# Attention and quantized feed-forward on 8 cores: scores through Wq Wk^T, values first, other statistics

**Profile.** How to read it: one execution, slowest core, us unless ns; L and a number is a source line. 1 busy time by engine, 2 the same in 40 slices (tenths; PEclk the granted TensorE clock), 3 DMA queues, 4 the chain that set the end, 5 groups by cost and what they waited for, 6 DMA issues and landing times.

```text
span 564.4 us, 6448 instructions; the slowest of 8 cores (548.6 to 564.4 us)
## 1 busy us (share of the span) xinstructions
PE 419.6 (74%) x1970; PEld 195.8 (35%) x2008; DVE 249.5 (44%) x425; ACT 171.8 (30%) x321; POOL 83.4 (15%) x48
## 2 busy tenths in 40 slices
PE   0259963999699999957987997978877776564444
PEld 0124432444344444423433443433423333232111
DVE  3433457443433334224344534554536545465420
ACT  4640039400200000023254244433534335343220
POOL 5000000000000000001111313132213313133311
PEclk9999995899799999978788887887869988888776
DMA  7999815100000000211020220221012210222001
GB/s 175 210 214 168 209 38 149 39 1 0 1 0 2 1 0 1 71 78 37 0 76 0 76 74 1 75 75 66 33 53 74 75 45 31 74 74 75 38 37 39
DMA packets 11457, 35.12 MB, mean 62 GB/s; under 512 B 896, under 2 KB 896, under 8 KB 11424
## 3 DMA queue, kind: packets, MB, share of 16 engines
q1 hardware_dynamic: 6336, 23.07, 12.0%
q0 software_dynamic: 5088, 11.63, 10.7%
HBM read 31.56 MB, written 8.39 MB: 71 GB/s over the span
## 4 chain that ended last, share of the span: by engine, by line
PE 56%; DVE 16%; issue 8%; DMA 8%; ACT 8%; another core or an unknown queue 1%; DVEq 1%; POOL 1%; ACTq 0%; POOLq 0%
PE psF L239 27%; PE psF L322 12%; PE psF L290 10%; DMA wk_sb<-wk 8%; PE psF L258 6%; DVE x L442 3%; DVE st L374 3%; DVE t L421 2%; DVE st L379 2%; DVE st L396 1%; DVE st L425 1%; ACT xqf L527 1%; ACT xqT L493 1%; DVE st L349 1%; ACT AT_sb L519 1%
## 5 line engine op out<-in xcount | busy, mean ns | idle before, releaser
L290 PE MATMUL psF<-wqt_sb,xqT 128*128 128x512 bf16 x246 | 80.0, 495 | 48.2 <-ACT xqT L493 28.9
L322 PE MATMUL psF<-Vt,AT_sb 128*128 128x512 bf16 x263 | 70.6, 425 | 18.2 <-DVE t L421 14.3
L258 PE MATMUL psF<-KT,QT 128*128 128x512 bf16 (+3 forms) x317 | 69.1, 378 | 1.1 <-DVE Vt L341 0.9
L239 PE MATMUL psF<-xnT,wq_sb 128*128 128x512 bf16 x249 | 60.5, 404 | 6.5 <-DMA wq_sb<-wq 5.8
L290 PEld LDWEIGHTS psF<-wqt_sb,xqT 128*128 128x128 bf16 x256 | 29.8, 120 | 93.2 <-issue 88.2
L205 POOL TENSOR_TENSOR outf<-t,x1b 128x1024 f32<-128x1024 f32 x16 | 37.6, 2351 | 154.6 <-DVE t L421 154.6
L239 PE MATMUL psF<-xnT,wk_sb 128*128 128x512 bf16 x251 | 55.6, 379 | 1.5 <-DMA wk_sb<-wk 1.2
L239 PE MATMUL psF<-wv_sb,xnT 128*128 128x512 bf16 x252 | 55.7, 379 | 0.2
L212 POOL TENSOR_TENSOR x1b<-x,bb_sb 128x1024 f32<-128x1024 f32 x16 | 37.6, 2350 | 95.9 <-DVE x L442 95.9
L503 ACT ACTIVATE A_sb<-psF,st 128x1024 bf16<-128x1024 f32 (+7 forms) x16 | 14.9, 932 | 108.8 <-DVE st L408 108.8
L322 PEld LDWEIGHTS psF<-Vt,AT_sb 128*128 128x128 bf16 x272 | 27.7, 106 | 55.6 <-issue 45.0
(11 more groups left out here) (65 smaller groups left out, 376.0 us busy)
## 6 DMA issues: line engine op xcount, KB each, us to landing
xr<-x SPq DMA_DIRECT2D x16, 512.0 KB, 4.0
y<-outf SPq DMA_DIRECT2D x16, 512.0 KB, 2.9
xbuf<-x SPq DMA_DIRECT2D x12, 512.0 KB, 6.3
xbuf<-x POOLq DMA_DIRECT2D x4, 512.0 KB, 7.5
wq_sb<-wq POOLq DMA_DIRECT2D x1, 2048.0 KB, 29.5
wk_sb<-wk POOLq DMA_DIRECT2D x1, 2048.0 KB, 45.3
wv_sb<-wv POOLq DMA_DIRECT2D x1, 2048.0 KB, 56.8
wqt_sb<-wqt POOLq DMA_DIRECT2D x1, 2048.0 KB, 61.6
```

The lines of the kernel that those rows point to most:

```text
L239: ins = te.matmul(psQ(g % NQB), lhsT, rhs, start=(kc == 0), stop=(kc == KC - 1))
L258: ins = te.matmul(score_ap(b, n), lhsT, KT[:, kc * S + b * 512: kc * S + b * 512 + n], start=(kc == 0), stop=(kc == KC - 1))
L290: ins = te.matmul(psMM[:, sl * 512:(sl + 1) * 512], xqT[j % 2][:, kc * 128:(kc + 1) * 128], wqt[:, kc * D + sl * 512: kc * D + (sl + 1) * ...
L322: ins = te.matmul(psMM[:, sl * 512:(sl + 1) * 512], AT_sb[:, jj * 128:(jj + 1) * 128], Vt[:, jj * D + sl * 512: jj * D + (sl + 1) * 512], ...
```

**Timings so far.**

| | before |
|---|---|
| time, median of 3 runs | 566.01 us (565.99 to 566.89) |
| profiled execution, its own time | 566.28 us |
| its span, slowest core | 564.4 us |
| busy: TensorE, VectorE, ScalarE, GpSimd | 419.6, 249.5, 171.8, 83.4 us |
| TensorE busy in 0 to 30, 30 to 50, 50 to 80, 80 to 110 us | 4.04, 15.48, 28.52, 16.41 us |
| TensorE busy in 110 to 140, 140 to 170, 170 to 200 us | 29.84, 25.32, 29.84 us |
| granted TensorE clock in 80 to 110, 110 to 140 us | 0.72, 1.00 |
| first matmul of the scores | 234.8 us |

**Reference program.**

```
# per sequence: x [2048, 1024]; Wq, Wk, Wv [1024, 1024]; weight_q [1024, 1024] int8
h  = layernorm(x)                         # (x - mean) / sqrt(var + 1e-5)
Q, K, V = h @ Wq, h @ Wk, h @ Wv
scores = where(causal, Q @ K.T / sqrt(1024), -inf)
x  = x + softmax(scores) @ V
h  = layernorm(x)
s  = maximum(amax(abs(h), -1), 1e-6) / 127
xq = clip(round(h / s), -128, 127)
x  = x + (xq @ weight_q.T) * s * weight_scale + bias
```

**Patch.**

- The host passes Wq and Wk transposed. M = Wq Wk^T is computed on the core (16 blocks), then QT = (h M)^T (32 blocks); the scores are QT against xnT. The 32 blocks of K are gone.
- Order on TensorE: values (32 blocks; the first six with their contraction in the order in which the quarters of Wv land, then two blocks for each tile behind the next tile's transposes), M, then QT.
- Statistics by bn_stats and bn_aggr on VectorE, which normalizes too; ScalarE only does the reciprocal root, and copies the value blocks out of PSUM.
- Weights are loaded in quarters on GpSimd's queue (Wv, then Wq and Wk by turns; wqt once the values are done), x on SyncE's queue into six buffers (was four), tile 4 and on behind the third quarter of Wv. Scale, bias, mask and the first two residual tiles are loaded without waiting for the projections.

```diff
-BATCHES = {3: [0], 11: [1], 15: [2, 3]}
+NV = 2 * NT
+NM = 2 * KC
+NQ = 4 * KC
+N_GROUPS = NV + NM + NQ
+NX = 6
...
+    groups = [("v", t, sl) for t in range(NT) for sl in range(2)]
+    groups += [("m", ac, sl) for ac in range(KC) for sl in range(2)]
+    groups += [("q", c, b4) for b4 in range(4) for c in range(KC)]
...
+        if kind == "m":
+            return (wqTs[:, kc * D + c * 128: kc * D + (c + 1) * 128],
+                    wkTs[:, kc * D + b4 * 512: kc * D + (b4 + 1) * 512])
+        return (Wm[:, kc * D + c * 128: kc * D + (c + 1) * 128],
+                xnT[:, kc * S + b4 * 512: kc * S + (b4 + 1) * 512])
...
         def sync_program(sy):
+            sy.dma_start(ident[:], ident_h).then_inc(sem["d_ident"], 16)
+            for t in range(NT):
+                if t == 4:
+                    sy.wait_ge(sem["d_wv2"], 16)
+                if t >= NX:
+                    sy.wait_ge(sem["s_xn"], t - NX + 1)
+                sy.dma_start(xbuf[t % NX][:], x_h[t * 128:(t + 1) * 128, :]).then_inc(
+                    sem[f"d_x{t % NX}"], 16)
...
-                    if i == 0:
-                        sy.wait_ge(sem["s_qkv"], N_GROUPS)
...
         def gpsimd_program(g):
+            for p in range(4):
+                load_pair(wvs, wv_h, p, f"d_wv{p}")
+            for p in range(4):
+                load_pair(wqTs, wqT_h, p, f"d_wq{p}")
+                load_pair(wkTs, wkT_h, p, f"d_wk{p}")
+            g.wait_ge(sem["s_grp"], NV)
+            g.dma_start(wqt[:].rearrange("p (c d) -> p c d", d=D),
+                        wqt_h.rearrange("(c p) d -> p c d", p=128)).then_inc(sem["d_wqt"], 16)
...
         def tensor_program(te):
+            def six_groups(g0, names):
+                for kc in range(KC):
+                    if kc % 2 == 0:
+                        for name in names:
+                            te.wait_ge(sem[f"{name}{kc // 2}"], 16)
+                    for g in range(g0, g0 + NQB):
+                        if kc == 0:
+                            bank_free(g)
+                        lhsT, rhs = grp_ops(*groups[g], kc)
+                        ins = te.matmul(psQ(g % NQB), lhsT, rhs, start=(kc == 0),
+                                        stop=(kc == KC - 1))
...
+            for t in range(4):
+                transposes(t)
+            te.wait_ge(sem["s_xnT"], 3)
+            six_groups(0, ["d_wv"])
+            for t in range(3, NT):
+                if t + 1 < NT:
+                    transposes(t + 1)
+                te.wait_ge(sem["s_xnT"], t + 1)
+                group(2 * t)
+                group(2 * t + 1)
+            six_groups(NV, ["d_wq", "d_wk"])
+            for g in range(NV + NQB, NV + NM):
+                group(g)
+            te.wait_ge(sem["s_evW"], NM)
+            for g in range(NV + NM, N_GROUPS):
+                group(g)
...
-                                            KT[:, kc * S + b * 512: kc * S + b * 512 + n],
+                                            xnT[:, kc * S + b * 512: kc * S + b * 512 + n],
...
         def vector_program(v):
+            def stats(t):
+                stt = st1[t % 4]
+                wait_x(v, t)
+                for k in range(2):
+                    v.bn_stats(stt[:, 6 * k:6 * k + 6],
+                               xbuf[t % NX][:, k * 512:(k + 1) * 512]).then_inc(sem["s_bn"], 1)
+                v.wait_ge(sem["s_bn"], 2 * t + 2)
+                v.bn_aggr(stt[:, 12:14], stt[:, 0:12]).then_inc(sem["s_stat"], 1)
+
+            def normalize(t):
+                stt = st1[t % 4]
+                v.wait_ge(sem["s_rstd"], t + 1)
+                wait(v, "s_trx", t - 2)
+                v.tensor_scalar(xnbuf[t % 3][:], xbuf[t % NX][:], stt[:, 12:13], stt[:, 17:18],
+                                ALU.subtract, ALU.mult).then_inc(sem["s_xn"], 1)
...
+            stats(0)
+            for t in range(NT):
+                if t + 1 < NT:
+                    stats(t + 1)
+                normalize(t)
+                if t >= 1:
+                    copy_out(t - 1)
+            copy_out(NT - 1)
+            for n, (kind, c, b4) in enumerate(groups[NV:]):
+                v.wait_ge(sem["s_grp"], NV + n + 1)
+                v.tensor_copy(grp_dst(kind, c, b4), psQ((NV + n) % NQB)).then_inc(sem["s_evW"], 1)
...
         def scalar_program(s):
+            for t in range(6):
+                rstd(t)
+            for t in range(NT):
+                copy_values(t)
+                if t + 6 < NT:
+                    rstd(t + 6)
```

More of the change, by code:

```diff
@@ L22 @@
 NQB = 6
-N_GROUPS = 96
+NV = 2 * NT
[3 more added lines that the diff above has]
+NX = 6
 ORDER = [t for z in range(NT // 2) for t in (NT - 1 - z, NT // 2 - 1 - z)]
-BATCHES = {3: [0], 11: [1], 15: [2, 3]}
 SEMS = (
-    "d_ident", "d_wq", "d_wk", "d_wv", "d_wqt", "d_mask", "d_wsb", "d_bb",
-    "d_xa0", "d_xa1", "d_xa2", "d_xa3", "d_xb0", "d_xb1", "d_xb2", "d_xb3",
+    "d_ident", "d_wqt", "d_mask", "d_wsb", "d_bb",
+    "d_wv0", "d_wv1", "d_wv2", "d_wv3", "d_wq0", "d_wq1", "d_wq2", "d_wq3",
+    "d_wk0", "d_wk1", "d_wk2", "d_wk3",
+    "d_x0", "d_x1", "d_x2", "d_x3", "d_x4", "d_x5",
     "d_xr0", "d_xr1", "d_y0", "d_y1",
-    "s_eps", "s_sum", "s_negm", "s_msq", "s_var", "s_sq", "s_ln", "s_rstd", "s_nmr", "s_xn",
-    "s_trx", "s_xnT", "s_qkv", "s_evac",
+    "s_eps", "s_bn", "s_stat", "s_ln", "s_rstd", "s_xn",
+    "s_trx", "s_xnT", "s_grp", "s_evV", "s_evW",
     "s_scores", "s_masked", "s_max1", "s_max2", "s_maxc", "s_bias", "s_exp", "s_lsum", "s_linv",
@@ L52, in build_nc @@
     x_h = nc.dram_tensor("x", [S, D], F32, kind="ExternalInput").ap()
-    wq_h = nc.dram_tensor("wq", [D, D], F32, kind="ExternalInput").ap()
-    wk_h = nc.dram_tensor("wk", [D, D], F32, kind="ExternalInput").ap()
+    wqT_h = nc.dram_tensor("wqT", [D, D], F32, kind="ExternalInput").ap()
+    wkT_h = nc.dram_tensor("wkT", [D, D], F32, kind="ExternalInput").ap()
     wv_h = nc.dram_tensor("wv", [D, D], F32, kind="ExternalInput").ap()
@@ L74, in build_nc @@
     mask = at("mask_sb", [128, 128], F32)
-    st1 = [at(f"st1_{i}", [128, 16], F32) for i in range(4)]
+    st1 = [at(f"st1_{i}", [128, 32], F32) for i in range(4)]
+    eps = at("eps", [128, 8], F32)
     st3 = [at(f"st3_{i}", [128, 16], F32) for i in range(4)]
+    wsb = at("wsb_sb", [128, D], F32)
+    bb = at("bb_sb", [128, D], F32)
+    xr = [at(f"xr{i}", [128, D], F32) for i in range(2)]
+    xnT = at("xnT", [128, KC * S], BF16)
+    Vt = at("Vt", [128, NT * D], BF16)
+    R = off[0]
+    wqTs = at("wqT_sb", [128, KC * D], BF16)
+    wkTs = at("wkT_sb", [128, KC * D], BF16)
+    off[0] = R
     QT = at("QT", [128, KC * S], BF16)
-    KT = at("KT", [128, KC * S], BF16)
-    Vt = at("Vt", [128, NT * D], BF16)
+    R = off[0]
+    wvs = at("wv_sb", [128, KC * D], BF16)
+    off[0] = R
     wqt = at("wqt_sb", [128, KC * D], BF16)
     R = off[0]
[L83 to L90, removed]
+    Wm = at("Wm", [128, KC * D], BF16)
+    xbuf = [at(f"xbuf{i}", [128, D], F32) for i in range(NX)]
+    xnbuf = [at(f"xnbuf{i}", [128, D], BF16) for i in range(3)]
+    p12_top = off[0]
     off[0] = R
-    wsb = at("wsb_sb", [128, D], F32)
-    bb = at("bb_sb", [128, D], F32)
     A_sb = at("A_sb", [128, S], BF16)
     AT_sb = at("AT_sb", [128, S], BF16)
-    xr = [at(f"xr{i}", [128, D], F32) for i in range(2)]
     x1 = [at(f"x1_{i}", [128, D], F32) for i in range(2)]
@@ L104, in build_nc @@
     outf = [at(f"outf{i}", [128, D], F32) for i in range(2)]
-    assert off[0] <= p12_end
-    nc.sbuf_base = p12_end
+    top = max(off[0], p12_top)
+    assert top <= nc.sbuf_top, f"SBUF overflow: {top} > {nc.sbuf_top}"
+    nc.sbuf_base = top
     psBF = nc.alloc_psum_tensor("psBF", [128, 2048], BF16)
@@ L126, in build_nc, with grp_dst, grp_ops @@
     psMM = psF3
[L130 to L137, removed]
+    groups = [("v", t, sl) for t in range(NT) for sl in range(2)]
+    groups += [("m", ac, sl) for ac in range(KC) for sl in range(2)]
+    groups += [("q", c, b4) for b4 in range(4) for c in range(KC)]
+    def grp_dst(kind, c, b4):
+        if kind == "v":
+            return Vt[:, c * D + b4 * 512: c * D + (b4 + 1) * 512]
+        if kind == "m":
+            return Wm[:, c * D + b4 * 512: c * D + (b4 + 1) * 512]
+        return QT[:, c * S + b4 * 512: c * S + (b4 + 1) * 512]
+    def grp_ops(kind, c, b4, kc):
+        if kind == "v":
+            return (xnT[:, kc * S + c * 128: kc * S + (c + 1) * 128],
+                    wvs[:, kc * D + b4 * 512: kc * D + (b4 + 1) * 512])
+        if kind == "m":
+            return (wqTs[:, kc * D + c * 128: kc * D + (c + 1) * 128],
+                    wkTs[:, kc * D + b4 * 512: kc * D + (b4 + 1) * 512])
+        return (Wm[:, kc * D + c * 128: kc * D + (c + 1) * 128],
+                xnT[:, kc * S + b4 * 512: kc * S + (b4 + 1) * 512])
     def wide(i):
@@ L155, in wait_x @@
         def wait_x(eng, t):
[L156 to L159, removed]
+            eng.wait_ge(sem[f"d_x{t % NX}"], 16 * (t // NX + 1))
         def sync_program(sy):
```

(113 more changed lines are left out.)

**Estimate beforehand.** TensorE's order and feeding bound it: first value matmul near 30 us, then 140 + 12 x 0.8 + 1 ends projections near 181 us, 53 earlier; 566 - 53 = 513. Predicted 514 us, range 502 to 528.

**Effect.** Faster: a run takes 10.3% less time than it did.

| | before | after |
|---|---|---|
| time, median | 566.45 us (4 runs) | 511.82 us (4 runs, 509.84 to 513.42) |
| ratio to before | | 0.897, 95% interval 0.8853 to 0.9087 |
| profiled execution, its own time | 566.28 us | 513.42 us |
| its span, slowest core | 564.4 us | 511.9 us |
| first matmul of the scores | 234.8 us | 180.8 us |

A forecast was written before the change was run, and what follows sets the result against it.

The forecast's parts named there:

- The product in the place of the keys: Projections: 16 blocks of Wq Wk^T replace 32 key blocks; 80 blocks, 640 matmuls, 140 us: 28 us less, all on the path.
- The idle time between the batches: Projections: each tile's 3.5 us of value matmuls and 0.8 of transposes outlast VectorE's 3.3 us; TensorE stays the bound.
- The start: Before the first value matmul: three quarters of Wv land near 21 us, tile 4 near 27, first value matmul near 30.
- The transposes: Between value matmuls on TensorE: 0.8 us per tile, counted for 12 tiles (13.0 us over 16 before).
- A matmul: Projections on TensorE: 0.219 us each, from 49 in 10.74 us.
- The second stage: Attention and feed-forward keep their 330 us, as the scores read xnT in the shape of KT.
- The feared loss of clock for good: Projections: denser matmuls halve TensorE's clock over 140 us, adding 140 us, about 653 us; chance of slower 0.02.

The follow-up runs named there:

- the first comparison: The kernel before against the changed kernel, four runs each, ahead of the experiments on other chips: 566.45 us and 511.82 us, ratio 0.897.

**Why the prediction came true.**

The kernel was forecast to take 514 us and took 511.8. The main cause of the gain is twofold: 128 matmuls fewer on an engine without gaps (about 26 us), and matmuls put where TensorE had stood idle between batches (about 27 us). Both were undone one at a time.

- **The product in the place of the keys: about 26 us.** Forecast: 16 blocks fewer, 28 us less, one microsecond back for the wait before the first use of the product. With the keys put back into the changed kernel it took 529.5 us against 503.7 on another chip, 25.8 more (26.2 when each is taken against the kernel before on its own chip). TensorE has only one gap from the first value block on (34.0 us), the 0.9 us before the first use of the product, so a removed matmul is worth nearly its full 0.216 us. Those 128 matmuls are 27.6 us, less that gap.
- **The idle time between the batches: about 27 us.** Forecast: 25 us of idle time gone, some 4 of them at the start, because every tile's 3.5 us of value matmuls and 0.8 us of transposes cover VectorE's 3.3 us for a later one (measured: 3.9 and 2.9 us). With the values in batches again, loads, product and statistics as changed, the kernel took 530.6 us, 26.9 more on the same chip. Before, the statistics of the next batch stood behind VectorE's copies of the last one, and TensorE did no projection matmuls from 78.6 to 98.9 and from 141.8 to 149.0 us. By the traces of the first comparison these gaps (27.4 us) and the slower matmuls behind them (3.7), less the 5.4 us of transposes that now stand between the matmuls, make 25.7 us. Batches in the changed kernel cost the same by another wait, VectorE held behind its own copy, so that 26.9 us lie so near is in part chance. 25.8 and 26.9 make 52.7, against the 52.5 us that the whole change gains there: if the two parts simply add, nothing much is left for the rest. The loads in quarters, the two queues and the six buffers were not undone.
- **The statistics themselves give little.** With the old ones in the changed kernel it took 505.2 us, 1.6 more, and the two intervals touch; with the new ones in the kernel before it took 560.5 us, 5 more than that kernel. So it is the order that closes the gaps; the new order alone in the kernel before was not tried. The forecast gave the statistics no term of their own, rightly.
- **The start was mis-sized.** The first value matmul was put near 30 us and came at 34.0. The third quarter of Wv landed at 21.4 us, near the estimated 21, but the x tile behind it took 8.8 us, not 6.3, while the weights went on arriving (DMA share 0.95 up to 30 us), and landed at 30.4, not 27. The chain behind it (1.3 us of statistics for tile 4, 0.8 of normalizing tile 3, 1.0 of its transposes, 0.5 between them) took 3.6 us where the forecast left 3. So the load is 3.4 of the 4.0 us. The start gave nothing against before (33.9 us), where 4 us had been forecast. It is the order that puts that load on the path: with tile 3 normalized ahead of the statistics of tile 4, the kernel took 494.9 us, 8.8 less (8.4 by the traces).
- **Two terms erred the other way.** The transposes were taken at 0.8 us per tile, the mean of before, most of them run on an idle engine; between matmuls eight take 0.45 us, 4 us less over twelve tiles. A matmul is 0.216 us, not 0.219, as the divisor 49 counted recorded matmuls only: 2 us. Against that stands 1.1 us of slow first matmuls after the start (48 in 11.49 us, later 48 in 10.36). These 6 us and the 5 us of start and slow matmuls cancel: the mechanisms held, but that the end is off by only 0.3 us, with parts off by up to 4, is luck. The sum: 34.0 + 138.2 + 5.4 + 0.9 + 1.1, and 0.7 for the last copy, is 180.3; the trace has 180.7, the forecast 181.
- **The second stage kept its time,** 331.1 us against 329.6. The feared loss of clock for good did not come: the granted clock is given as 1.00 (2.4 GHz) on every core up to 180 us, and 16 matmuls take 3.45 us through the whole stretch from 46 us on. The given clock does not show the slower matmuls of the start, where the first ones come 0.43 us apart.

The Trainium skill ("TensorE: Matmul & The Clock Gate", section "Wait — 56ns, not 53.3ns?") puts matmuls of 512 columns 215.7 ns apart when warm and 426.7 ns when cold. This case's traces agree: 3.45 us for 16 is 0.216 us, and in the kernel with tile 3 normalized ahead of the statistics of tile 4, the weight loads of the first matmuls after the idle start, one for each matmul, begin 0.42 to 0.43 us apart.

**What to carry to other kernels.**

Removed matmuls were worth nearly their full time here because the engine had no gaps any more, so find the gaps first and ask what stands ahead of the work in each engine's order. Where preparation on one engine (2.9 us per tile) is shorter than TensorE's work on a tile (3.9 us), put one tile's matmuls behind the next tile's transposes: with batches both engines stood still by turns, each waiting for the other. The same look at the start, at what tile 3's normalization stands behind, showed another 8 to 9 us for one exchanged pair of steps.

**What the hardware showed that I had not expected.**

- Batching the values cost 26.9 us, where I had estimated 9 to 13 from VectorE's uncovered work: VectorE, held by one copy for 10.61 us, had the statistics of all later tiles standing behind it.
- The same second stage took 331 us on core 5 and 317 on core 6 in one execution. In the profiled execution of the changed kernel, core 5 had a granted clock of 0.81 from 181 to 500 us and a span of 511.9 us, core 6 of the same die 0.88 and 498.1 us; when the changed kernel was run again elsewhere, all eight cores had 0.87 to 0.89 in that stretch and spans of 498 to 502 us. Up to 180 us the clock was given as 1.00 on all. The scores began at 180.8 us on the slowest core of the first and at 183.4 on that of the second, so the difference between the two, 511.8 and 503.7 us, is made in the stage where TensorE waits between its bursts. What decides there which core falls back was not found.
- Eight transposes took 1.01 us on an idle TensorE and 0.45 us between matmuls.
